# A mixture-of-experts feed-forward stage rebuilt as one block, with one-hot slot finding and gathers

### Which function is being tuned?

```python
gates = sigmoid(xf @ Wg)                      # xf: layer-normalised, T x 256
vals, idx = top_k(gates, 2)
vals = vals / vals.sum(axis=-1, keepdims=True)
w = zeros((T, E)).at[arange(T)[:, None], idx].add(vals)
shared = silu(xf @ Ws1) * (xf @ Ws3) @ Ws2    # 256 -> 512 -> 256
h = silu(einsum('td,edf->tef', xf, We1)) * einsum('td,edf->tef', xf, We3)
routed = einsum('tef,efd,te->td', h, We2, w)
x = x + (shared + routed) / 3
```

### Which lines change?

The two blocks of a stage become one. Statistics, transposes and logits of the token pairs stand between the first 14 shared steps. A shared step takes 256 tokens in place of 512, so there are 64. Logits are computed with the gate weights as the stationary operand and 256 tokens moving, and turned back by a small matmul. Ranks over tiles come from matmuls in place of VectorE's doubling sums. A token's row is stored once, in token order; which token holds which slot is found with 64 matmuls of one-hot matrices (128 rows, 256 moving columns), and GpSimd gathers each slot tile's rows by these numbers. Shared weights are loaded and split in quarters. Residual additions stand at other steps, experts 1 and 2 are loaded during the shared steps, and the table has 71 tiles. Attention A fills one blank tile in place of the table.

```diff
-SLOT_TILES = TOP * TILES + E
-QUADS = SLOT_TILES // 4
-GT = 4
-GROUPS = TILES // GT
-STEPS = GROUPS * KF
-PAIRS = TILES // 2
+SLOT_TILES = TOP * TILES + E - 1
+TABLE = SLOT_TILES + 1
+QUADS = TABLE // 4
+GT = 2
+PAIRS = TILES // GT
+STEPS = PAIRS * KF
+PAIR = GT * P
+LAG = 2
+HOTS = TOP * TILES
-                def gate_logits(u):
-                    wait(pe, high_ready, u + 1)
-                    wait(pe, low_ready, u + 1)
-                    for i in range(2):
-                        t = 2 * u + i
-                        for x_part, w_part in PASSES:
-                            for k in range(KD):
-                                last = nc.tensor.matmul(LOGITS[:, t * E:(t + 1) * E], xn_T(x_part, k, t * P, P),
-                                                        w_g_parts[:, w_part, k, :], start=x_part + w_part + k == 0,
-                                                        stop=x_part == 1 and k == KD - 1)
-                    last.then_inc(logits_ps, 1)
+            def gate_logits(u):
+                wait(pe, high_ready, u + 1)
+                wait(pe, low_ready, u + 1)
+                wait(pe, logits_copied, u)
+                for part in range(2):
+                    for k in range(KD):
+                        last = nc.tensor.matmul(LOGITS_T, w_g_parts[:, k, :], xn_T(part, k, u),
+                                                start=part + k == 0, stop=part + k == KD)
+                last.then_inc(logits_ps, 1)
+            def turn_logits(u):
+                wait(pe, logits_copied, u + 1)
+                for i in range(GT):
+                    t = GT * u + i
+                    last = nc.tensor.matmul(GATING[:, t * E:(t + 1) * E], logits_T[:, u % 2, i * P:(i + 1) * P],
+                                            fold[:], start=True, stop=True)
+                last.then_inc(gates_ps, 1)
...
-                def shared_step(q):
-                    wait(pe, hid_ready, q - 1)
-                    shared_up(q, SHARED_UP[2 * q % 3], 0, a_ps)
-                    wait(pe, gate_ready, q)
-                    shared_up(q, SHARED_UP[(2 * q + 1) % 3], FF, b_ps)
-                    if q > 0:
-                        shared_down(q - 1)
+            def shared_step(q):
+                if q < KF:
+                    wait(pe, s_low_ready, 2 * (q + 1))
+                wait(pe, gate_ready, q)
+                shared_up(q, SHARED_GATE, 0, a_ps)
+                wait(pe, hid_ready, q)
+                shared_up(q, SHARED_UP, FF, b_ps)
+                if q >= LAG:
+                    shared_down(q - LAG)
+            def place_tokens(j):
+                wait(pe, hot_row_ready, j + 1)
+                wait(pe, hot_tile_ready, 2 * (j + 1))
+                nc.tensor.matmul(PLACED[:, 0:2 * HALF], hot_row[:, j % RH, :], hot_tile[:, j % RH, :],
+                                 start=j == 0, stop=j == HOTS - 1).then_inc(placed_ps, 1)
+            pe.wait_ge(consts_ready, 6)
+            transpose_tokens(0)
+            transpose_tokens(1)
+            pe.wait_ge(wg_low_ready, 1)
+            gate_logits(0)
+            for q in range(STEPS):
+                if q + 2 < PAIRS:
+                    transpose_tokens(q + 2)
+                shared_step(q)
+                if q < PAIRS:
+                    turn_logits(q)
+                if q + 1 < PAIRS:
+                    gate_logits(q + 1)
+                if q == 23:
+                    pe.wait_ge(route_consts, 16)
+                    count_tokens()
+                if q == 25:
+                    pe.wait_ge(hot_tile_cleared, 1)
+                    pe.wait_ge(earlier_ready, 1)
+                    rank_tokens()
+                if 31 <= q < 53:
+                    for j in range(3 * (q - 31), min(3 * (q - 30), HOTS)):
+                        place_tokens(j)
...
-                for t in range(TILES):
-                    wait(pool, scattered[t % 4], 16 * TOP * (t // 4))
-                    for k in range(TOP):
-                        pool.indirect_dma_start(out=rows_d[:, :],
-                                                out_offset=bass.IndirectOffsetOnAxis(ap=slots[:, k, t:t + 1], axis=0),
-                                                in_=xn_all[:, t, :], in_offset=None).then_inc(scattered[t % 4], 16)
...
+            def hot_rows(j):
+                k, t = j % TOP, j // TOP
+                wait(pool, placed_ps, j - RH + 1)
+                nc.gpsimd.tensor_scalar(hot_row[:, j % RH, :], row_no[:], of_row[:, k, t:t + 1], None, ALU.is_equal)\
+                    .then_inc(hot_row_ready, 1)
+            def get_rows(s, r):
+                number = ids[:, s:s + 1] if isinstance(s, int) else ids[:, bass.ds(s, 1)]
+                wait_apart(pool, x_ps, s - 3)
+                wait_apart(pool, w_chosen, s - 3)
+                if not isinstance(s, int) or s >= 4:
+                    wait_apart(pool, x_loaded[r], 4 * (s - r))
+                nc.gpsimd.tensor_copy(idx_get[:, r, :], number).then_inc(idx_get_ready, 1)
+                wait_apart(pool, idx_get_ready, s + 1)
+                pool.indirect_dma_start(out=x_t[:, r, :], out_offset=None, in_=rows_d[:, :],
+                                        in_offset=bass.IndirectOffsetOnAxis(ap=idx_get[:, r, :], axis=0))\
+                    .then_inc(x_loaded[r], 16)
...
-                with pool.Fori(1, QUADS - 1) as m:
-                    for r in range(4):
-                        token_ids(4 * m + r + 1, (r + 1) % 4)
-                        add_y(4 * m + r, r)
+            with pool.Fori(1, QUADS - 2) as m:
+                for r in range(4):
+                    get_rows(4 * m + r + 4, r)
+                    add_y(4 * m + r, r)
...
-                def load_x(s, r):
-                    tile = s if isinstance(s, int) else act.snap(s)
-                    wait_apart(act, idx_add_ready, s - 3)
-                    wait_apart(act, w_chosen, s - 3)
-                    wait_apart(act, x_ps, s - 3)
-                    act.dma_start(x_t[:, r, :], rows_d[bass.ts(tile, P), :]).then_inc(x_loaded[r], 16)
+            for q in range(STEPS):
+                silu_shared(q)
+                if q < PAIRS:
+                    copy_logits(q)
+                if q + 3 < PAIRS:
+                    normalise(q + 3)
+                if q + 2 < PAIRS:
+                    high(q + 2)
+                high_of_hid(q)
+                if q == PAIRS:
+                    act.wait_ge(gates_ps, PAIRS)
+                    nc.scalar.activation(gates[:].rearrange("p t e -> p (t e)"), GATING[:, 0:TILES * E], ACT.Sigmoid)\
+                        .then_inc(gates_ready, 1)
+                if q == 6 * KF + 2:
+                    act.wait_ge(b_ps, 6 * KF)
+                    load_expert(act, 1)
+                if q == 12 * KF + 2:
+                    act.wait_ge(b_ps, 12 * KF)
+                    load_expert(act, 2)
+            act.wait_ge(b_ps, STEPS)
+            load_expert(act, 3)
...
+            def hot_tiles(j):
+                k, t = j % TOP, j // TOP
+                wait(dve, placed_ps, j - RH + 1)
+                nc.vector.tensor_scalar(hot_tile[:, j % RH, 0:TABLE], tile_no[:], in_tile[:, k, t:t + 1],
+                                        from_row[:, k, t:t + 1], ALU.is_equal, ALU.mult).then_inc(hot_tile_ready, 1)
+                nc.vector.tensor_scalar(hot_tile[:, j % RH, HALF:HALF + TABLE], tile_no[:], in_tile[:, k, t:t + 1],
+                                        float(TILES - t), ALU.is_equal, ALU.mult).then_inc(hot_tile_ready, 1)
+            for q in range(STEPS):
+                if q >= KF + LAG and q % KF == LAG:
+                    u = (q - LAG) // KF - 1
+                    add_residual(GT * u)
+                    add_residual(GT * u + 1)
+                shared_hid(q)
+                if q + 1 < KF:
+                    shared_low(q + 1)
+                if q + 4 < PAIRS:
+                    mean_and_var(q + 4)
+                if q + 2 < PAIRS:
+                    low(q + 2)
...
+                if 30 <= q < 52:
+                    for j in range(3 * (q - 30), min(3 * (q - 29), HOTS)):
+                        hot_tiles(j)
+                if q == 53:
+                    tokens_of_slots()
...
-                sp.wait_ge(b_ps, STEPS)
-                for e in range(1, SLOTS):
-                    load_expert(sp, e)
```

More of the change, by code:

```diff
@@ L244, in _ @@
             sp.wait_ge(blank_ready, 1)
[L245 to L249, removed]
+            for rows_d in token_rows:
+                sp.dma_start(rows_d[T:T + P, :], blank[:]).then_inc(blanks_filled, 16)
             store_v(0, 0, 0)
@@ new lines, in build_ffn @@
+        row_no_i = sb("row_no_i", [P, P], I32)
+        part_no = sb("part_no", [P, 1])
+        part_no_i = sb("part_no_i", [P, 1], I32)
+        pad_no = sb("pad_no", [P, 1])
+        before = sb("before", [P, E, E])
+        top = sb("top", [P, TOP, TILES])
+        pick = sb("pick", [P, TOP, TILES, E])
+        first = sb("first", [P, TILES])
```

(255 more changed lines are left out.)

1224 lines of the change are left out of this document (513 added, 711 removed).

### What did one profiled run look like?

One profiled execution on the slowest core, in us unless ns is written; L12 is line 12 of the kernel. 1 busy time (PEld: TensorE's weight loads), 2 busy tenths in 40 slices (PEclk: granted clock), 3 DMA queues, 4 the chain that ended last, 5 costly groups with the idle time before them and its releaser, 6 DMA issues. The chain is left out here.

```text
span 2528.2 us, 61457 instructions
## 1 busy us (share of the span) xinstructions
PE 2300.5 (91%) x16896; PEld 1787.0 (71%) x16897; DVE 1596.4 (63%) x3935; ACT 1341.2 (53%) x2931; POOL 1129.6 (45%) x1249
## 2 busy tenths in 40 slices
PE   6999999969987999994999998999997998799998
PEld 3444444438876888882777777777776887688887
DVE  5888888854533454443888887887885453344444
ACT  4888888854222322221777776777774322222232
POOL 4777777753372333335333332333333246233333
PEclk9999999975998999997999999999997699899999
DMA  4777777752346544335111111111112235554432
GB/s 128 205 207 208 207 208 203 204 173 99 97 158 192 152 102 103 56 48 179 34 39 44 46 46 42 42 39 42 46 46 91 75 124 190 157 136 104 102 54 44
DMA packets 258846, 282.76 MB, mean 112 GB/s; under 512 B 27090, under 2 KB 224210, under 8 KB 254546
## 3 DMA queue, kind: packets, MB, share of 16 engines
q1 hardware_dynamic: 211922, 226.25, 29.9%
q0 software_dynamic: 26880, 35.93, 8.2%
q10 hardware_dynamic: 19872, 18.38, 2.8%
HBM read 135.74 MB, written 110.39 MB: 97 GB/s over the span
## 5 line engine op out<-in xcount | busy, mean ns | idle before, releaser
L1132 DVE CUSTOM_DVE_ANT_0 ab_e_t<-ab_s,ab_toep 128x512 f32<-128x512 f32 x512 | 347.3, 689 | 130.2 <-PE ab_s L1286 129.4
L1865 ACT ACTIVATE f_gate<-f_bank 128x512 f32<-128x512 f32 x208 | 124.4, 598 | 492.3 <-PE f_bank L2220 353.6
L401 ACT ACTIVATE aa_e_t<-aa_s,aa_neg_max 128x512 f32<-128x512 f32 x512 | 350.5, 707 | 53.0 <-DVE aa_neg_max L470 52.2
L1042 ACT ACTIVATE ab_e_t<-ab_e_t,ab_neg_max 128x512 f32<-128x512 f32 x512 | 363.4, 721 | 23.1 <-DVE ab_neg_max L1132 23.1
L470 DVE TENSOR_REDUCE aa_neg_max<-aa_s 128x1 f32<-128x512 f32 x512 | 334.9, 684 | 36.4 <-PE aa_s L573 32.2
L1294 PE MATMUL ab_et<-ab_ident_r,ab_e_t 128*128 128x128 f32 x2048 | 319.0, 279 | 22.4 <-DVE ab_e_T L1142 19.1
L2220 PE MATMUL f_bank<-f_ring,f_x_T_high 128*128 x1152 | 334.0, 412 | 2.1 <-ACT f_x_T_high L1875 2.1
L968 POOL TENSOR_SCALAR ab_parts<-ab_qk 128x512 fp32r<-128x512 f32 x68 | 100.6, 1496 | 446.9 <-DVE ab_qk L1110 446.9
L1294 PEld LDWEIGHTS ab_et<-ab_ident_r,ab_e_t 128*128 128x128 f32 x2048 | 231.2, 141 | 92.6 <-issue 41.1
L2114 DVE TENSOR_TENSOR f_hid_T_low<-f_bank,f_hid_T_high 128x512 fp32r<-128x512 f32 x144 | 99.6, 692 | 302.1 <-ACT f_hid_T_high L1881 302.1
L1286 PE MATMUL ab_s<-ab_k_T,ab_q_apart 128*128 128x512 f32 x512 | 248.1, 486 | 15.6 <-issue 8.6
(11 more groups left out here) (225 smaller groups left out, 4726.2 us busy)
## 6 DMA issues: line engine op xcount, KB each, us to landing
f_ring<-experts_up SPq DMA_DIRECT2D x16, 2048.0 KB, 8.9
f_x_t<-slot_rows ACTq DMA_DIRECT2D x138, 130.0 KB, 2.3
aa_k_T<-aa_qk_T SPq DMA_DIRECT2D x132, 128.0 KB, 2.4
ab_q_apart<-ab_q_T SPq DMA_DIRECT2D x66, 256.0 KB, 3.8
slot_rows<-aa_blank SPq DMA_DIRECT2D x64, 260.0 KB, 2.8
experts_up<-aa_w_split SPq DMA_DIRECT2D x32, 512.0 KB, 3.4
f_ring<-experts_down SPq DMA_DIRECT2D x16, 1024.0 KB, 11.3
aa_w_raw<-in_L_ffn_We SPq DMA_DIRECT2D x33, 256.0 KB, 2.7
```

The costliest lines, as they stand in the source:

```text
L401: nc.scalar.activation(e_t[:, g, e, :], S[e][:], ACT.Exp, bias=shift, scale=-1.0, accum_out=den[:, g, e:e + 1]).then_inc(exp_done, 1)
L1042: nc.scalar.activation(e_t[:, q, :], e_t[:, q, :], ACT.Exp, bias=neg_max[:, q:q + 1], scale=-1.0)\
L1132: nc.vector.tensor_tensor_reduce(out=e_t[:, s % 8, :], in0=S[(k * 16 + s) % 3][:], in1=toep[:, s, at:at + SEQ], scale=1.0, scalar=3.0e38, ...
```

### How fast was the old version?

| what | value |
|---|---|
| time, median of 3 | 2528.95 us (2528.6 to 2532.16) |
| profiled execution | 2529.91 us, its span 2528.2 us |
| busy share of the span | PE 91%, PEld 71%, DVE 63%, ACT 53%, POOL 45% |
| second stage: gating, shared, routed begin at | about 1925, 1998, 2142 us; the stage ends with the span |
| longest waits of PE in it | 13.9 us for ACT f_hid_T_high, 10.5 us for f_w_g_parts, 6.5 us for the DMA of f_x_t |
| routed tile in the chain of waits | one L2242 group of 12 matmuls to the next, 2503.61 to 2508.49 us |
| GpSimd's indirect DMAs, busy | scatter of rows 1060 ns, adding scatter 1572 ns |
| elementwise pass, 128x256 / 128x512 | DVE about 420 / 690 ns, ACT 386 / 598 ns |

### What was predicted before the run?

TensorE was taken to bound the feed-forward stage except at its two seams; 26 us before steady routed work plus 4.9 for the tile give 31 per stage, 62 for two: 2466 us, 8 times in 10 between 2425 and 2508.

### Faster or slower?

The edit saved 2.7% of the run time.

The changed kernel takes 2463.7 us (median of 4 runs, 2457.65 to 2464.62) against 2529.44 us before (2528.6 to 2532.16): a ratio of 0.9733, 95% interval 0.972 to 0.9745, or 65.7 us less. The execution profiled after the change was the fastest, 2457.65 us with a span of 2455.9 us, so its differences add up to 72 us. Where its 6 us against the other three went stays open.

A forecast was written before the change was run, and what follows sets the result against it.

The forecast's parts named there:

- Gating at half clock: Ahead of the shared steps: gating ran from 1925 to 1998 us at granted clock 0.50; the change takes this separate block away.
- The first 14 shared steps: Start of the shared steps: 14 steps at 4.2 us carry statistics, transposes and logits, with some 3 us on VectorE and ScalarE each.
- the other 50: Rest of the shared steps: 50 steps at 2.5 us, with the routing.
- The lead-in up to the first shared step: Start of the feed-forward stage, from 1925 us: 25 us of lead-in, where it was 14 before.
- the stretch up to steady routed work: From 1925 us, ahead of steady routed work: 212 us in place of 238, 26 us less per stage.
- 64 steps of 256 tokens: Shared steps: 64 at 2.1 us each are no dearer than 32 of 512 tokens at 4.14 us.
- The stall at the routed seam: Shared to routed steps: scatters, sum stores and three expert loads collide, TensorE works 15.0 of 30 us; 3 us of seam after.
- The routed rate: Routed tiles: stays at TensorE's 4.9 us a tile, since a cast and a gather, about 1.8 us, fit into GpSimd's idle 2.81.
- the saved tile: Routed tiles: one of 72 goes away, which gives 4.9 us more per stage.
- the forecast 31: Whole feed-forward stage: 26 us ahead of steady routed work and 4.9 for the tile, 31 us per stage, 62 for two.
- The strongest way to a slower kernel: Routed tiles: gathers lengthen adding-scatter rounds from 4.57 to 5.6 us, 107 us lost against 62 gained, 2574 us; slower overall 0.08.

### Why was the prediction right, and where some of its terms were off?

The main cause of the measured 65.7 us: the gating work was moved in between shared-expert steps, where TensorE runs at the full clock, and the loads of experts 1 to 3 were moved away from in front of the last sum stores, on whose landing GpSimd's adding scatters wait. With both undone, and everything else of the change kept, the kernel took 2529.97 us (1.001 of before); with only the gating put apart 2504.94 us, with only the loads put late 2500.12 us, against 2463.7 us.

- Gating at half clock was said to be what the first part removes. Right. With the gating put apart again in its new form, it ran at a granted 0.50 with TensorE busy 10.00 of 10 us, and a pair of token tiles took 2.77 us; mixed in it added 1.55 us to a step.
- The first 14 shared steps, which carry the gating work, were priced at 4.2 us, the other 50 at 2.5. They took 3.8 and 2.53 us. TensorE is 15.00 of 15 us busy in the former: the 3 us of work on VectorE and ScalarE did not set the pace.
- The lead-in up to the first shared step was mis-sized: 25 us forecast from 2.1 us ahead of attention B's end, 15.9 measured from that end in the second stage (18.4 in the first). The statistics of the first pair and the first quarter of the shared weights come in beside each other, and the first shared step starts 5.3 us after the first transposes. With the 14 steps this makes the stretch up to steady routed work 34.2 us shorter where the forecast had 26. The forecast also held 64 steps of 256 tokens to be no dearer than 32 of 512; at 2.13 and 4.14 us they are 4 us dearer, which its 2.5 us a step covered.
- The stall at the routed seam was put down to scatters, sum stores and three expert loads that collide. Right on stores and loads, wrong on the scatters, the last of which was issued at 2134.64 us, ahead of the first load at 2138.49; and too coarse in how: the adding scatters wait for the last sum stores, and those stood behind 9.4 MB on the same queue. The kernel before with only these stores issued first took 2510.42 us, 18.3 less. With the row numbers of the first four tiles copied ahead of that wait, it took 2521.3 us, only 7.5 less: the Silu waited 9.79 us at the fifth tile's row numbers instead. The 64 scatters had a cost of their own just before, 6.5 us of TensorE waiting for the first tile's rows, which the new slot finding takes away.
- The routed rate was to stay and the saved tile to give 4.9 us. In the first stage it gave 4.7. In the second it gave 2.2: a routed tile takes 4.99 us on average, not 4.95, and 69 of them eat 2.7 us of it. TensorE waited there 4.5 us for gathered rows, where it had waited 0.9 us. The tail from the last down product to the end also grew, from 12.2 to 15.8 us, which was not in the sum: the last adding scatter starts 7.5 us after the last down products start, where it was 4.4. So the total, 32.8 us in the second stage against the forecast 31, is close in part because a gain set too low met a gain set too high and a loss left out.
- The strongest way to a slower kernel, gathers that lengthen the rounds of the adding scatters from 4.57 to 5.6 us, did not happen at that size: a round of 4.77 us stays under the 4.84 of a steady tile. In small it did, in the second stage: behind a round that an expert load stretches (to 10.04 us at most), the rounds no longer catch up at 4.5 to 4.7 us, and single tiles took up to 7.08 us, where 6.00 was the most in the steady steps before.

What stays open: how the remaining parts (slot finding by matmuls, gathers, steps of 256 tokens, the new form of gating, one tile less) weigh against each other. Only their sum is measured, and it is 1 us. The traces show two that nearly cancel. In the first stage of the kernel with both undone the gating block is 48.6 us long where it was 60.3, and the stretch from the first shared step to the first routed matmul 156.2 us where it was 145.2; shared steps with slot finding take 2.5 to 2.9 us against 2.13 without.

### What carries over to other kernels?

A stage that TensorE fills with small matmuls can run at half its clock and still look fully busy; look at the granted clock of the stretch, and mix such work into a stage of large matmuls. Ahead of a bulk load, look for small transfers on the same queue whose landing something waits for: issuing them first gave 18 us here. A wait that is removed where it shows can come back at the next buffer limit, so follow it to the transfer that starts it. When work is put beside a serial chain, compare the new round with the tile that it must keep up with also for the time after a delay: 4.77 against 4.84 us fits and catches up with nothing.

### What did the runs show of the hardware?

With the gating put apart in its new form, TensorE stayed at a granted 0.50 (1.2 GHz) up to the first shared step, 20 us of it busy 20.00 of 20 us (580 to 600) with 128-column transposes, matmuls of 8 columns, and matmuls of 256 columns into 16 rows. In the shared steps behind it, 256-column products into 128 rows from 605 us on, it was at 1.00 (2.4 GHz) from 610 us.

Four stores of 128 KB on a queue took 12.8 us (median, first seam) to land behind 9.4 MB of loads on that queue, 1.8 us when issued ahead of them, and 4.0 us (6.1 at the second seam) with 3.1 MB of loads going on another. An adding scatter landed in 3.9 us without such loads, and in 8.7 us (median of two) beside 9.4 MB of them.

The instruction after an adding scatter begins about 1.0 us after the scatter does (2303.70 to 2304.74), though its record is 1.6 us long, so busy records of GpSimd overlap. Idle time is no measure of what is left either: the 1.01 us ahead of an adding scatter stayed the same whether TensorE, VectorE or a DMA had ended the wait.
